# Turning routed rows, gated products and f by transposing DMAs instead of on TensorE, with the down products two slots later

## Chip, core and metric

The kernel runs on one core of one Trainium2 chip. The metric is the device time in microseconds (us) of one execution. Engines are called PE (TensorE), DVE (VectorE), ACT (ScalarE), POOL (GpSimd) and SP (SyncE).

## What is computed

The input x has 2048 rows (4 blocks of 512) of 512 float32 values. A layer norm is followed by a mixer (an up projection, a causal convolution over four rows, SiLU gates, a down projection), an MLP with ReLU, and a residual. A second layer norm gives `f`, and the mixture of experts works on `f`:

```python
probs = softmax(f @ gate_w.T)
_, idx = top_k(probs + gate_b, 6)                 # 6 of 16 experts for each row
for e in experts:                                 # H = 352
    h = silu(f @ W1[e].T + B1[e]) * (f @ W3[e].T + B3[e])
    y += c[:, e, None] * (h @ W2[e].T + B2[e])    # c: probs of the chosen ones, else 0
z = silu(f @ ws1.T + bs1) * (f @ ws3.T + bs3) @ ws2.T + bs2      # shared expert, H = 704
out = x + y + z
```

## The kernel before

Every product is made of three float16 passes (`PASSES`, L38): each operand is a high half plus a low half, and high x high, high x low and low x high are summed in PSUM. Weights are scaled by 64, split into halves by ACT (high) and DVE (low), and the expert weights are stored to DRAM (`e_split`) during the MLP.

TensorE contracts over partitions, so each activation is needed with its features on partitions. The kernel turns it on PE: float32 128x128 transposes into PSUM (`ring`), then a high half by ACT and a low half by DVE.

`plan()` (L61) writes out the order of work by hand; each engine walks the same list of steps. A unit is an up product ("U", L582) with its nonlinearity, and a down product ("D", L593) two units later. The steps ("T", 2, b, h) turn block b of f, two for each block; ("G", b) is the router's gate product, ("P", b) the ranks. "final" (L860) writes f in natural layout into `nat`, and `store_f` (L424) puts it into the DRAM tensor `f_rows`.

The routed rows are packed into 111 slots (`N_SLOTS`) of 128 rows, each of one expert. For slot s:

- POOL (`gather`, L541) picks 128 row numbers and gathers rows of `f_rows` (float32, 256 KB) into one of two buffers `xrow`. It waits until PE has turned the slot that used the buffer.
- PE turns the rows (`slot_rows`, L651, instructions at L655: four transposes). ACT (L826) and DVE (L1213) make the halves `xs`.
- PE computes gate and up (`slot_up`, L658, 24 matmuls at L666, 352 columns). DVE adds the biases (L1223 and L1226), ACT applies SiLU (L831), DVE multiplies (L1230).
- PE turns the result (`slot_hidden`, L671, instructions at L675: three transposes). ACT (L836) and DVE (L1235) make the halves `hid`.
- PE computes the down product (`slot_down`, L678, nine matmuls at L683, 512 columns). ACT scales it out of PSUM (L843) and issues the store to `y_rows` (L848).

PE's loop (L752) has in each turn, for two slots: turn the hidden of s-1, up of s, turn the rows of s+1, down of s-1. ACT's loop is at L936, DVE's at L1354. Each of these engines works strictly in its written order. SP loads expert weights into three buffers (`load_expert`, L437), a buffer being free when the last down product of its expert is done.

After the loop, `tail` holds the shared expert's second half together with 96 output additions: POOL gathers 128 rows of `y_rows` into one of four buffers (L569), DVE adds them with their weights into `acc` (`add_output`, L1240). A few of these already run in the last four slots (`EARLY_ADDS`, L57: nine in all). The first one waits until 106 slots are stored.

## Time and profile before

| | |
|---|---|
| median of three runs | 1697.64 us (1697.23 to 1697.92) |
| profiled execution | 1693.65 us, span 1691.9 us |
| busy | PE 1544.5 us (91%), DVE 901.9 (53%), ACT 582.2 (34%), POOL 331.4 (20%) |
| mean granted TensorE clock | 0.971 of full speed |
| DMA | 238.24 MB, 141 GB/s over the span |
| chain that ended last | PE 57%, DVE 20%, DMA 11%, ACT 6% |

The span runs from the first instruction to the last; the profiled time is 1.75 us longer. The mixer and MLP take the first 715 us or so, the first half of the shared expert lasts until 830 us, the routed slots until about 1543 us, the rest is the tail. "Busy" of PE is the union of matmul records, which overlap each other; what a group of matmuls really takes on PE is read from one start to the next.

### The profile page before, as it was taken

Reading aid. Unit: us, or ns where it says so; the run is one execution under the profiler, and the core shown is the slowest. Engines: PE = TensorE matmul, PEld = TensorE weight load, DVE = VectorE, ACT = ScalarE, POOL = GpSimd, SP = SyncE. Lnnn points to the kernel's source line nnn. Section 1 sums busy time; section 2 is a strip of 40 time slices with the busy share of each in tenths; the row PEclk is TensorE's granted clock in tenths of the full one; section 3 lists DMA queues with packets and bytes.
Section 4 is the critical chain, followed back from the end, with each engine's and each line's share of the span. In section 5 each row is a group of like instructions: output and inputs, shape, how many; then the busy total and the mean of one; then the engine's idle time right before and its main releaser. Section 6 shows DMA issues by size and latency. Waiting matters only on the chain.

```text
span 1691.9 us, 28031 instructions
## 1 busy us (share of the span) xinstructions
PE 1544.5 (91%) x8420; PEld 832.2 (49%) x8421; DVE 901.9 (53%) x1694; ACT 582.2 (34%) x879; POOL 331.4 (20%) x430
## 2 busy tenths in 40 slices
PE   4789999889889898998999999999999999999784
PEld 2344444344334344443566666666666666665331
DVE  6667577655544566666544443444444344445665
ACT  4654455433323343331133333333333333332110
POOL 0000000000000006456111111111111111115664
PEclk9899999999999999999999999999999999999887
DMA  4211010267767675301522424648425222225567
GB/s 142 91 48 50 1 50 14 75 226 254 273 232 242 232 247 196 119 26 62 203 91 87 144 79 152 229 172 303 164 84 199 87 74 87 81 80 164 173 168 229
DMA packets 83103, 238.24 MB, mean 141 GB/s; under 512 B 13108, under 2 KB 14644, under 8 KB 79976
## 3 DMA queue, kind: packets, MB, share of 16 engines
q1 hardware_dynamic: 47336, 153.81, 25.8%
q0 software_dynamic: 19728, 54.59, 11.1%
q10 hardware_dynamic: 15984, 29.11, 4.5%
q8 instruction: 34, 0.56, 0.1%
q14 instruction: 21, 0.17, 0.0%
HBM read 161.79 MB, written 75.68 MB: 140 GB/s over the span
## 4 chain that ended last, share of the span: by engine, by line
PE 57%; DVE 20%; DMA 11%; ACT 6%; issue 3%; POOL 2%; SPq 1%; DVEq 0%; ACTq 0%; POOLq 0%
PE ring L666 24%; PE downs L683 13%; PE ring L582 9%; PE downs L593 6%; DMA staged<-w_moe 5%; DMA rows<-y_rows,out_i 3%; DVE tmp L1025 3%; PE ring L655 3%; DVE moe L980 2%; DVE acc L1303 2%; PE ring L675 2%; DVE weights L980 2%; POOL rows L569 2%; DMA staged<-w_mlp 1%; ACT moe L806 1%
## 5 line engine op out<-in xcount | busy, mean ns | idle before, releaser
L582 PE MATMUL ring<-xt,weights 128*128 128x512 f16 x2048 | 472.6, 383 | 21.4 <-DVE h L1032 9.0
L666 PE MATMUL ring<-weights,moe 128*128 x2664 | 416.1, 313 | 6.3 <-issue 4.4
L593 PE MATMUL downs<-weights,hidden 128*128 128x512 f16 x1408 | 346.8, 397 | 66.8 <-DVE acc L1303 57.9
L582 PEld LDWEIGHTS ring<-xt,weights 128*128 128x128 f16 x2048 | 200.6, 99 | 265.4 <-DVE h L1032 10.9
L666 PEld LDWEIGHTS ring<-weights,moe 128*128 128x128 f16 x2664 | 255.9, 98 | 145.4 <-issue 19.1
L593 PEld LDWEIGHTS downs<-weights,hidden 128*128 128x128 f16 x1408 | 141.5, 101 | 251.3 <-issue 88.2
L532 POOL DMA_INDIRECT token_at<-token_no,table_i x96 | 97.5, 1016 | 703.1 <-DVE table_i L1133 675.1
L683 PE MATMUL downs<-weights,moe 128*128 x999 | 233.7, 379 | 0.0
L1235 DVE TENSOR_TENSOR moe<-ring,moe 128x384 f16<-128x384 f32 x111 | 61.9, 558 | 239.7 <-ACT moe L836 239.7
L831 ACT ACTIVATE moe<-moe 128x352 f32<-128x352 f32 x111 | 55.2, 497 | 280.0 <-DVE moe L1223 280.0
L683 PEld LDWEIGHTS downs<-weights,moe 128*128 128x128 f16 x999 | 97.8, 98 | 93.3 <-issue 0.3
L980 DVE SCALAR_TENSOR_TENSOR moe<-staged,moe 128x1088 f16<-128x1088 f32 (+1 forms) x70 | 87.6, 1262 | 102.4 <-ACT moe L806 102.0
L1223 DVE SCALAR_TENSOR_TENSOR moe<-ring,staged 128x352 f32<-128x352 f32 x111 | 58.3, 525 | 149.1 <-issue 122.8
L549 POOL DMA_INDIRECT rows<-f_rows,tokens_now x111 | 109.9, 990 | 90.1 <-POOL tokens_now L546 86.9
L806 ACT ACTIVATE moe<-staged 128x1088 f16<-128x1088 f32 (+1 forms) x70 | 75.5, 1084 | 142.6 <-DMA staged<-w_moe 131.7
L546 POOL COPY tokens_now<-tokens 128x1 int32 x111 | 20.1, 181 | 495.1 <-PE ring L655 489.6
L569 POOL DMA_INDIRECT rows<-y_rows,out_i x96 | 100.8, 1050 | 57.5 <-DVE acc L1247 37.4
L843 ACT ACTIVATE rows<-downs 128x512 f32<-128x512 f32 x111 | 66.3, 597 | 126.0 <-PE downs L683 126.0
L1247 DVE SCALAR_TENSOR_TENSOR acc<-rows,weight_k,acc 128x512 f32<-128x512 f32 x96 | 69.4, 750 | 44.9 <-DMA rows<-y_rows,out_i 44.8
L1025 DVE SCALAR_TENSOR_TENSOR tmp<-xpad,convp,tmp 128x512 f32<-128x512 f32 x96 | 72.1, 751 | 28.4 <-ACT tmp L885 26.0
L836 ACT ACTIVATE moe<-ring 128x384 f16<-128x384 f32 x111 | 54.4, 490 | 78.3 <-ACT rows L843 77.5
L1213 DVE TENSOR_TENSOR moe<-ring,moe 128x512 f16<-128x512 f32 x111 | 75.9, 684 | 1.5 <-ACT moe L826 1.5
(176 smaller groups left out, 1215.8 us busy)
## 6 DMA issues: line engine op xcount, KB each, us to landing
staged<-w_moe SPq DMA_DIRECT2D x64, 544.0 KB, 5.4
e_split<-moe SPq DMA_DIRECT2D x64, 544.0 KB, 3.7
weights<-e_split SPq DMA_DIRECT2D x16, 2176.0 KB, 8.8
y_rows<-rows ACTq DMA_DIRECT2D x111, 256.0 KB, 2.4
rows<-x SPq DMA_DIRECT2D x8, 1024.0 KB, 5.4
staged<-w_mlp SPq DMA_DIRECT2D x8, 1024.0 KB, 4.7
staged<-w_mix SPq DMA_DIRECT2D x8, 768.0 KB, 5.3
staged<-b_moe SPq DMA_DIRECT2D x16, 352.0 KB, 9.6
```

Of the source, the lines that this page charges most:

```text
L532: pool.indirect_dma_start(token_at, bass.IndirectOffsetOnAxis(ap=table_i[:, b, t, k:k + 1].bitcast(U32), axis=0), token_no[:, b * NT + t:b ...
L549: pool.indirect_dma_start(xrow[:, par, :], None, f_rows, bass.IndirectOffsetOnAxis(ap=tokens_now[:, par:par + 1].bitcast(U32), axis=0)).th ...
L569: pool.indirect_dma_start(got(n), None, y_rows[0:FIRST_SLOTS[k] * SLOT, :], bass.IndirectOffsetOnAxis(ap=out_i[:, b, t, k:k + 1].bitcast(U ...
L582: mm = pe.matmul(ring[:, 2 * slot + m, :], w_of(pw, w0, P), rows_t(px, k), start=(k == 0 and n == 0), stop=(k == KD - 1 and n == 2))
L593: mm = pe.matmul(downs[:, t, :], hidden[:, hslot, ph, c, t * P:(t + 1) * P], w_of(pw, UP + c * D, D), start=(first and c == 0 and n == 0), ...
L666: mm = pe.matmul(ring[:, m, 0:HE], xs[:, par, px, k * P:(k + 1) * P], expert(j, (2 * k + m) * HE, HE, pw), start=(k == 0 and n == 0), stop ...
L683: mm = pe.matmul(downs[:, par, :], hid[:, par, ph, c * P:(c + 1) * P], expert(j, EUP + c * D, D, pw), start=(c == 0 and n == 0), stop=(c = ...
L806: act.activation(dst, staged[:, i % 2, 0:cols], ACT.Copy, scale=WS).then_inc(w_high, 1)
L980: dve.scalar_tensor_tensor(out=low, in0=staged[:, i % 2, 0:cols], scalar=WS, in1=high, op0=ALU.mult, op1=ALU.subtract).then_inc(w_ready, 1)
L1025: ins = dve.scalar_tensor_tensor(out=tmp[:, u % 2, :], in0=xpad[:, u % 2, tap:tap + TB], scalar=convp[:, cc, tap:tap + 1], in1=tmp[:, u % ...
L1213: dve.tensor_tensor(xs[:, par, 1, :], ring[:, 2, :], xs[:, par, 0, :], ALU.subtract).then_inc(r_xs, 1)
L1247: dve.scalar_tensor_tensor(out=acc[:, b, t, :], in0=got(n), scalar=weight_k[:, b, t, k:k + 1], in1=acc[:, b, t, :], op0=ALU.mult, op1=ALU. ...
```

## The change

- `f_rows` holds float16 halves: 512 high then 512 low values for each row (same bytes). In "final" ACT now computes each row block twice: into `nat` (float32) and rounded into `frow` (high half). A new step "low" lets DVE write the low half (one instruction over 2048 values), after which SP stores f. A new step "turn" lets ACT issue four transposing DMAs, [128 rows x 1024] float16 to `xt`, counted by `f_turned`. The PE steps ("T", 2, b, h), with their evacuations by ACT and DVE, are gone.
- Slots: POOL gathers the halves into `xrow`; ACT issues one transposing DMA for each slot, [128 x 1024] float16 into a ring of four `xs` buffers (`x_turned`). DVE multiplies gate and up in natural layout; ACT writes the high half, DVE the low half into `hrow`, and ACT issues a second transposing DMA, [128 x 768], into a ring of four `hid` buffers (`h_turned`). The transposes on PE, and the two evacuations behind each, are gone.
- The down product of slot s follows the up product of s+2 (before: of s+1). The up products alternate between two pairs of PSUM banks. The scaling of the down result moves from ACT to DVE, run three slots later; the store is still issued by ACT.
- Expert weights are loaded in two DMAs: the up part (free once the last up product is read, counted by `e_loaded`) and the down part (`d_loaded`). `slot_down` has a register load and a wait of its own for it.
- `EARLY_ADDS` goes from (0, 0, 4, 5) to (0, 0, 2, 3). The first seven slots (`FIRST`) and the last four are written out; 100 run in loops of four.

```diff
-EARLY_ADDS = (0, 0, 4, 5)
+RING = 4
+FIRST = 7
+EARLY_ADDS = (0, 0, 2, 3)
-        for n, step in enumerate((("T", 2, b, 0), ("T", 2, b, 1), ("G", b), ("P", b))):
+        for n, step in enumerate((("low", b), ("turn", b), ("G", b), ("P", b))):
-    steps += down(ahead - 2) + [("RT", 0)] + down(ahead - 1) + [("RU", 0), ("RT", 1)]
+    steps += down(ahead - 2) + down(ahead - 1)
...
 (POOL)
                 if free is not None:
-                    pool.wait_ge(r_xt, free)
+                    pool.wait_ge(x_turned[free[0]], free[1])
...
 (PE)
+            with pe.Fori(0, LOOPED // RING) as t:
+                for i in range(FIRST, FIRST + RING):
+                    s = t * RING + i
+                    slot_up(s, i, t * 16 + turned(i)[1], t * RING + (i - 1))
+                    slot_down(t * RING + (i - 2), i - 2, t * 16 + turned(i - 2)[1], t * RING + (i - 3))
...
 (ACT)
+            def slot_rows(s, i, landed, free):
+
+                act.wait_ge(rows_loaded[i % 2], landed)
+                if free is not None:
+                    act.wait_ge(r_up, free)
+                act.sem_inc(turning, 1)
+                act.dma_start_transpose(xs[:, i % RING], xrow[:, i % 2, :]).then_inc(x_turned[i % RING], 16)
+            def slot_hidden(s, i, free):
+
+                act.wait_ge(r_h, s + 1)
                 if free is not None:
+                    act.wait_ge(h_turned[(i - 2) % RING], free)
+                act.activation(hrow[:, i % 2, 0:HE], un, ACT.Copy).then_inc(r_hhi, 1)
+            def turn_hidden(s, i, free):
+
+                act.wait_ge(r_hid, s + 1)
+                if free is not None:
+                    act.wait_ge(r_dn, free)
+                act.sem_inc(turning, 1)
+                act.dma_start_transpose(hid[i % RING], hrow[:, i % 2, :]).then_inc(h_turned[i % RING], 16)
+            def slot(s):
+
+                slot_silu(s)
+                if s + 2 < N_SLOTS:
+                    one_rows(s + 2)
+                if s >= 3:
+                    store_slot(s - 3, s - 3)
+                slot_hidden(s, s, turned(s - 2)[1] if s >= 2 else None)
+                turn_hidden(s, s, s - 3 if s >= 4 else None)
+                    elif kind == "turn":
+                        b = step[1]
+                        act.wait_ge(low_ready, b + 1)
+                        for t in range(NT):
+                            act.dma_start_transpose(
+                                xt[:, b].rearrange("p h k n -> p (h k) n")[:, :, t * P:(t + 1) * P],
+                                frow[:, t].rearrange("p h n -> p (h n)")).then_inc(f_turned, 16)
...
 (DVE)
+            def slot_hidden(s, i):
+
+                dve.wait_ge(r_hhi, s + 1)
+                dve.tensor_tensor(hrow[:, i % 2, HP:HP + HE], un, hrow[:, i % 2, 0:HE], ALU.subtract
                                   ).then_inc(r_hid, 1)
+            def slot_sums(s, i, free):
+
+                dve.wait_ge(r_dn, s + 1)
+                if free is not None:
+                    dve.wait_ge(y_stored[i % 2], free)
+                dve.tensor_scalar(yout[:, i % 2, :], downs[:, i % 2, :], 1 / WS, None, ALU.mult).then_inc(r_y, 1)
+            def slot(s):
+
+                if s >= 3:
+                    one_sums(s - 3)
+                slot_up(s, s)
+                slot_hidden(s, s)
```

## Rows read from the trace of the kernel before

**Rows 1.** Busy time by stretch: start:end, length, engines, PE clock, DMA share, GB/s
```profile
core 0: us, PE busy (x) PEld busy (x) DVE busy (x) ACT busy (x) POOL busy (x), PEclk, DMA share, GB/s
560.00:800.00 240.00, 212.32 (x1173) 101.15 (x1172) 154.16 (x485) 84.38 (x98) 93.97 (x93) 0.96 0.43 141
843.00:1524.00 681.00, 675.90 (x4242) 427.94 (x4240) 283.21 (x530) 220.50 (x425) 124.19 (x213) 1.00 0.38 133
1551.00:1692.00 141.00, 96.82 (x408) 41.04 (x405) 87.29 (x126) 14.61 (x23) 87.55 (x83) 0.84 0.63 188
```

**Rows 2.** Timeline of one slot: start, length, engine, line, instructions, idle before
```profile
1002.35 0.98 POOL L549 DMA_INDIRECT rows<-f_rows,tokens_now  x1 [0.79 <-POOL tokens_now L546]
1002.99 0.49 PE L675 MATMUL ring<-ident,h 128*128 128x128 f32 x3
1003.19 0.60 ACT L843 ACTIVATE rows<-downs 128x512 f32<-128x512 f32 x1 [1.26 <-PE downs L683]
1003.32 3.74 PE L666 MATMUL ring<-weights,moe 128*128 x24
1003.96 0.34 ACTq L848 DMA_DIRECT2D y_rows<-rows  x1
1004.66 0.49 ACT L836 ACTIVATE moe<-ring 128x384 f16<-128x384 f32 x1 [0.87 <-ACT rows L843]
1005.19 0.56 DVE L1235 TENSOR_TENSOR moe<-ring,moe 128x384 f16<-128x384 f32 x1 [2.51 <-ACT moe L836]
1006.90 0.60 PE L655 MATMUL ring<-ident,rows 128*128 128x128 f32 x4
1006.96 0.52 DVE L1223 SCALAR_TENSOR_TENSOR moe<-ring,staged 128x352 f32<-128x352 f32 x1 [1.21 <-issue]
1007.34 2.11 PE L683 MATMUL downs<-weights,moe 128*128 x9
1009.28 0.49 PE L675 MATMUL ring<-ident,h 128*128 128x128 f32 x3
```

**Rows 3.** One line's instructions (L843): durations ns, first and last start
```profile
L843 ACT ACTIVATE rows<-downs x111: 597/597/598, 842.9 to 1550.9; 128x512 f32<-128x512 f32 x111
```

**Rows 4.** Waits, 900 to 1500: who for whom, total us, times, longest
```profile
POOL tokens_now L546 <- PE ring L655: 412.4, 93, 4.8
DVE moe L1223 <- issue: 106.4, 80, 1.5
PE ring L666 <- issue: 3.2, 14, 0.4
```

**Rows 5.** DMA issues: issuing queue, count, KB each, median us to landing
```profile
y_rows<-rows ACTq DMA_DIRECT2D x111, 256.0 KB, 2.4
weights<-e_split SPq DMA_DIRECT2D x16, 2176.0 KB, 8.8
staged<-b_moe SPq DMA_DIRECT2D x16, 352.0 KB, 9.6
rows<-f_rows,tokens_now POOLq DMA_INDIRECT x111, 3.4
```

**Rows 6.** Groups of instructions: busy us, mean ns, idle before
```profile
L831 ACT ACTIVATE moe<-moe 128x352 f32<-128x352 f32 x111 | 55.2, 497 | 280.0 <-DVE moe L1223 280.0
L1230 DVE TENSOR_TENSOR h<-h,moe 128x352 f32<-128x352 f32 x111 | 58.3, 525 | 16.4 <-ACT moe L831 14.4
L788 ACT ACTIVATE rows<-acc,small 128x512 f32<-128x512 f32 x16 | 11.7, 801 | 2.0 <-DVE small L997 2.0
L1271 DVE TENSOR_TENSOR acc<-acc,rows 128x2048 f32<-128x2048 f32 x4 | 9.1, 2281 | 0.0
```

**Rows 7.** Lines L611 and xt, 560 to 800: PE transposes of f and their evacuations
```profile
L611 PE MATMUL ring<-ident,rows x64: 272/273/473, 582.3 to 743.2; 128*128 128x128 f32 x64
  DVE xt L1277: 15.3, 4
L870 ACT ACTIVATE xt<-ring x8: 1001/1005/1006, 585.0 to 743.6; 128x1024 f16<-128x1024 f32 x8
L1277 DVE TENSOR_TENSOR xt<-ring,xt x8: 1210/1218/1225, 586.7 to 744.6; 128x1024 f16<-128x1024 f32 x8
```

**Rows 8.** Timeline of ACT, 631 to 650, and of PE there
```profile
631.24 1.00 ACT L900 ACTIVATE hidden<-ring 128x1024 f16<-128x1024 f32 x1
646.00 1.11 ACT L806 ACTIVATE moe<-staged 128x1088 f16<-128x1088 f32 x1 [11.39 <-DMA staged<-w_moe]
649.70 1.97 PE L611 MATMUL ring<-ident,rows 128*128 128x128 f32 x8 [5.54 <-DVE xt L1277]
```

**Rows 9.** Chain that ended last around the first slots: start, length, what
```profile
790.85 4.09 PE downs L593 x12
800.13 2.59 PE downs L593 x12
830.81 3.60 PE ring L666 x24
```

**Rows 10.** The tail: gathers of y_rows, their first and last start, and waits after 1551
```profile
L569 POOL DMA_INDIRECT rows<-y_rows,out_i x96: 940/962/1409, 1524.2 to 1681.2; - x96
DVE acc L1247 <- DMA rows<-y_rows,out_i: 42.8, 48, 2.8
POOL rows L569 <- DVE acc L1247: 28.0, 29, 3.6
1537.50 1.21 POOL L569 DMA_INDIRECT rows<-y_rows,out_i  x1 [8.07 <-DVE acc L1247]
```

More of the change, by code:

```diff
@@ L275, in layer @@
         e_loaded = sem("e_loaded")
+        d_loaded = sem("d_loaded")
         b_loaded = sem("b_loaded")
         y_stored = [sem(f"y_stored{i}") for i in range(2)]
-        r_xt = sem("r_xt")
-        r_xhi = sem("r_xhi")
-        r_xs = sem("r_xs")
+        x_turned = [sem(f"x_turned{i}") for i in range(RING)]
+        h_turned = [sem(f"h_turned{i}") for i in range(RING)]
+        f_turned = sem("f_turned")
+        low_ready = sem("low_ready")
+        turning = sem("turning")
         r_gate = sem("r_gate")
@@ L327, in layer, with turned @@
         dve_step = sem("dve_step")
+        def turned(s):
+            return s % RING, 16 * (s // RING + 1)
         def got(n):
@@ L449, in load_expert @@
                                         max_val=N_SLOTS)
-                    sp.wait_ge(r_dn, end)
+                    sp.wait_ge(r_un, end)
                 if j:
@@ L488, in _ @@
                     load_x(step[1] + 1)
-                elif kind == "final":
+                elif kind == "low":
                     store_f(step[1])
@@ L554, in _ @@
             pool.wait_ge(stored, 16 * NB)
-            gather(0, 0, None)
-            gather(1, 1, None)
-            with pool.Fori(0, (N_SLOTS - 3) // 2) as t:
-                for par in range(2):
-                    gather(t * 2 + (2 + par), par, t * 2 + (1 + par))
-            gather(N_SLOTS - 1, 0, N_SLOTS - 2)
+            pool.wait_ge(f_turned, 16 * NT * NB)
+            for s in range(FIRST):
+                gather(s, s % 2, turned(s - 2) if s >= 2 else None)
+            with pool.Fori(0, LOOPED // RING) as t:
+                for i in range(FIRST, FIRST + RING):
+                    which, least = turned(i - 2)
+                    gather(t * RING + i, i % 2, (which, t * 16 + least))
+            for s in range(FIRST + LOOPED, N_SLOTS):
+                gather(s, s % 2, turned(s - 2))
             for n in range(NB * NT * TOP):
@@ L649, in slot_buffer, with slot_loads, slot_up @@
                 return pe.value_load(slot_row[0:1, bass.ds(s * TABLE + 2, 1)], min_val=0, max_val=EBUFS - 1)
-            def slot_rows(s, par, landed):
-                pe.wait_ge(rows_loaded[par], landed)
-                for k in range(KD):
-                    tr = pe.transpose(ring[:, 2, k * P:(k + 1) * P], xrow[:, par, k * P:(k + 1) * P], ident[:])
-                tr.then_inc(r_xt, 1)
-            def slot_up(s, par, j):
-                loads = pe.value_load(slot_row[0:1, bass.ds(s * TABLE + 1, 1)], min_val=1, max_val=E)
+            def slot_loads(s):
+                return pe.value_load(slot_row[0:1, bass.ds(s * TABLE + 1, 1)], min_val=1, max_val=E)
+            def slot_up(s, i, x_landed, free):
+                j, loads = slot_buffer(s), slot_loads(s)
                 pe.wait_ge(e_loaded, loads * 16)
-                pe.wait_ge(r_xs, s + 1)
+                pe.wait_ge(x_turned[i % RING], x_landed)
+                if free is not None:
+                    pe.wait_ge(r_un, free)
                 for m, done in enumerate((r_gate, r_up)):
@@ L669, in slot_up, with slot_down @@
                     mm.then_inc(done, 1)
-            def slot_hidden(s):
-                pe.wait_ge(r_h, s + 1)
-                for c in range(3):
-                    tr = pe.transpose(ring[:, 3, c * P:(c + 1) * P], un[:, c * P:(c + 1) * P], ident[:])
-                tr.then_inc(r_ht, 1)
-            def slot_down(s, par, j):
-                pe.wait_ge(r_hid, s + 1)
+            def slot_down(s, i, h_landed, free):
+                j, loads = slot_buffer(s), slot_loads(s)
+                pe.wait_ge(d_loaded, loads * 16)
+                pe.wait_ge(h_turned[i % RING], h_landed)
+                if free is not None:
+                    pe.wait_ge(r_y, free)
                 for c in range(3):
                     for n, (ph, pw) in enumerate(PASSES):
-                        mm = pe.matmul(downs[:, par, :], hid[:, par, ph, c * P:(c + 1) * P],
+                        mm = pe.matmul(downs[:, i % 2, :], hid[i % RING][:, ph * 3 + c, :],
                                        expert(j, EUP + c * D, D, pw), start=(c == 0 and n == 0),
```

236 lines of the change are left out of this document (108 added, 128 removed).

## The prediction

> **What bounds the kernel now.** I read the stretches first: from 843 to 1524 us PE is busy 675.90 of 681 us at full granted clock, ACT only 220.50 and DVE 283.21 [rows 1]. So the routed slots run at PE's pace. Their pitch is read from L843, which runs once for each slot: 111 starts from 842.9 to 1550.9 are 708.0/110 = 6.44 us each [rows 3]. The timeline of one slot shows what PE does in it, from start to start [rows 2]: turn the hidden 1002.99 to 1003.32 = 0.33 us, up products 1003.32 to 1006.90 = 3.58, turn the rows 1006.90 to 1007.34 = 0.44, down products 1007.34 to 1009.28 = 1.94. Together 6.29; the other 0.15 of the mean pitch is small issue gaps. The transposes cost 0.77 us a slot. After the slots the tail is different: DVE waits for gathers of y_rows (42.8 us) and POOL for DVE (28.0) [rows 10], with PE busy 96.82 of 141 us [rows 1].
>
> **Removed from PE in the slots.** 111 x 0.77 = 85 us, if PE stays the bound. Pitch then 6.44 - 0.77 = 5.67 us. PE loads four registers a slot instead of two; its waits on "issue" before the up products are 3.2 us in 600 [rows 4], since its sequencer runs ahead, so I cost this at nothing, and at up to 0.2 us a slot were the cover gone.
>
> **Does the rest keep up at 5.67?** The new ring of work goes ACT and DVE, each in its written order. Links by rows: ACT high half (0.49, L836) [rows 2]; DVE low half (0.56, L1235) [rows 2]; then in parallel ACT issues the turn of the hidden (Th), while DVE scales the down sums (0.60, taken from ACT's L843) [rows 3], loads two registers and writes the gate sum (1.21 of issue gap plus 0.52) [rows 2]; then SiLU 0.50 [rows 6]; then ACT issues the turn of the rows (Tx), then the store (0.34, with up to 0.36 behind it) [rows 2], then the next high half. If nothing overlaps and Th is small: 0.49 + 0.56 + 0.60 + 1.21 + 0.52 + 0.50 + 0.5 + 0.1 of semaphores = 4.5, plus Tx. If DVE's register loads run under its two earlier instructions and ACT's sequencer issues while its datapath still works on the SiLU, about 1.1 us less: 3.4 + Tx. Th is free up to about 1.7 us, beyond which it adds in full. DVE's multiply (0.53) [rows 6] lies under Tx and the store.
>
> **Tx and Th are shown by no row.** Low end: the plain 256 KB DMA on the same queue, 0.34 us to issue [rows 2]. High end: POOL's indirect DMA of 128 rows takes 0.98 us [rows 2]; the turned rows consist of 128 x 8 pieces of 128 values, and eight times 0.98 is 7.8 us. I take 1.6 us for the rows and three quarters, 1.2, for the hidden: nearer to the low end in kind (ACT's own hardware queue, regular pattern), between them in the number of pieces. The ring then needs 5.0 to 6.1 us, around PE's 5.67. I take a pitch of 5.75: PE-bound in most slots, with small slips.
>
> The nearest row is the plain store: 256 KB issued in 0.34 us [rows 2]. The Trainium skill (Advanced Engine Details and Errata, "X-Bar Transpose (TRN2)") says transposing DMAs are as fast as regular ones; by that rule the ring needs under 5 us and the time would be PE's floor, the rival "PE alone" below. Against the change speaks another page of the Trainium skill (DMA: Bandwidth & Descriptors, in its section on the accelerated HWDGE, a table whose first column is for earlier generations), which gives 262,144 sequencer cycles for 8,192 SBUF-to-SBUF tiles, 32 a tile. With tiles of 16 x 128 values and 1.2 GHz (the tile by its section "DMA Transpose (X-bar)", the clock by Advanced Engine Details and Errata, "Clock Domains") an estimate is 1.7 us for 64 tiles plus some 0.5 to start. No row here shows either.
>
> **Latency.** The down product comes two slots later, so from the end of an up product to its down product PE has 2 x 5.67 = 11.3 us. The chain needs DVE, ACT, DVE, ACT, DVE (about 2.9 us), the issue (1.2) and a landing; 256 KB land in 2.4 us on this queue [rows 5]: 6.5 us, hidden. The row side is tighter: two `xrow` buffers, so gather, landing, turn and landing of slot s must fit in two slots. POOL's pick and gap 1.0, landing 3.4 [rows 5], Tx 1.6, landing 2.4, some 0.8 of waiting for ACT's place in its order: 9.2 of 11.5 us. Before, POOL waited 412.4 us in 93 slots here [rows 4], 4.4 a slot; that cover shrinks to about 2.3 for two slots. The 16 expert loads of 2176 KB landing in 8.8 us [rows 5], now in two parts, can hold up a gather or a turn behind them; 16 x 0.5 us = 8 us at worst, contained in the slip of 0.08 a slot (9 us).
>
> **Slots in sum.** 110 x (6.44 - 5.75) = -76 us. The first slots: before, the first up product starts at 830.81 right behind the last down product [rows 9]. Now ACT must first end its list, then issue, and the first down product waits for a chain of 8 us with 3.6 us of an extra up product to cover some of it. +3 us.
>
> **f.** 64 transposes leave PE [rows 7]: 64 x 0.11 (0.44 for four) = -7 us. PE also waited 15.3 us on the evacuations in four places [rows 7], but the longest, 5.54 us, goes back to ACT waiting 11.39 us for expert pieces [rows 8]; that wait stays late, and G or the next unit's ReLU meets it. ACT: 16 x 0.80 more in "final" [rows 6] against 8 x 1.0 of evacuations gone [rows 7]; DVE 4 x 2.3 (a 2048-wide instruction, [rows 6]) against 8 x 1.2 gone. ACT issues four turns in a row, 6.4 us at Tx = 1.6, in front of its ReLU and splits; a ReLU has about one unit (10.4 us) of slack. SP's store waits for "low", some 5 us later than before, and the weight loads are queued behind it on SP; ACT's splits wait for these. Between -15 and +15; I take -4.
>
> **Tail.** The down of slot 105 is stored about two slots later, so nine early additions become five. The 96 gathers run from 1524.2 to 1681.2, 1.65 us each, of which 8.07 in one hold-up [rows 10]; four more behind the slots are 4 x 1.55 = +6 us. This part is set by gathers and DVE, so nothing covers it.
>
> **Sum.** -76 + 3 - 4 + 6 = -71 us. On the profiled execution, 1693.65 (span 1691.9) becomes 1623; the median of the runs shown is 4 us higher, so 1697.64 - 71 = 1626.6, given as 1626.
>
> **The rivals.**
> PE alone (chance 0.22): Tx under 1.1, pitch 5.60 to 5.67, f at -10. -85 + 3 - 10 + 6 = -86 us: 1611.
> The forecast, with ACT's issues just keeping up, pitch 5.7 to 6.2 (chance 0.34): own range 1615 to 1680.
> ACT's issue time takes PE's place (chance 0.30, slower): the same ring with Tx above 1.9 without overlap, or 3.0 with it, is above 6.44. At Tx 2.5 and Th 1.9 it is 4.5 + 2.5 + 0.2 = 7.2, or +84 us, with 9 for fill and tail: 1790. At Tx 4 and Th 3, Th adds 1.3: 9.8 without overlap and 8.7 with it, +250 to +370 us: 1950 to 2070. For it: ACT was busy 220.50 of 681 us only because it issued one cheap DMA a slot [rows 1]. Against it: 3 us of ACT a slot are free. The skill's 32 cycles a tile is this rival at its near edge; by the page's estimate of 2.2 us the ring is 6.7 and the time 1736.
> The round trip of the row buffers (chance 0.12, slower): the transposing DMA's landing, not its issue. The pitch is half of (5.2 + turn from issue to landing), and passes 6.44 at 7.7 us. For it: pieces land slowly in one row, 352 KB of b_moe in 9.6 us [rows 5]; at that rate 256 KB take 7.0 us beyond the issue, and both turns (448 KB) 12.2 us of queue a slot. Pitch 6.9 to 12: 1750 to 2300. PE's idle gaps would then bring the clock down as well: behind 7.8 us of idle twelve down products took 4.09 us, otherwise 2.59 [rows 9].
> The transposes were no bound after all, gain and loss cancel (chance 0.02): 1697, hardly, since PE is full there.
>
> **Chances and range.** By over 0.2% (3.4 us, about what a measurement of this kernel can tell from no change) faster: 0.56; within it 0.02; slower 0.42. The likeliest case's own range is 1615 to 1680. To hold 8 in 10 the range starts at 1602 (PE's floor with a better f part) and must take in the nearer half of the slower cases: up to 1920.
>
> **What would show it.** In the profile after: the up products 24 apart by about 3.58 and the down by 1.94, with no transposes between; the pitch of the stores, 5.75; DMA issue on ACT's queue, 1.6 and 1.2 us. If PE waits for `h_turned` or `x_turned`, and these come right behind a long issue on ACT, the second rival holds; if issues are short and landings long, with POOL waiting for the turn, the round trip. The forecast falls most easily with Tx: 1 us more on it costs up to 110 us. It would also be wrong if f's turns stopped ACT's ReLU for long between 600 and 750 us.

## The result and the profile after

The changed kernel takes 1827.68 us (median of 4 runs, 1825.66 to 1831.22) beside 1697.43 for the kernel before on the same chip: the ratio is 1.0772, 95% interval [1.0755, 1.0790]. It is slower by 7.7%, where 1626 us, faster by 71 us, was forecast. The profiled execution has a span of 1825.6 us, 133.7 more than the 1691.9 of before.

Where the 133.7 us are is read from one instruction that each slot has once on DVE, the gate sum (L1223 before, L1249 after). The first starts at 833.4 us before and at 874.4 after: +41.0. From there 110 pitches, 6.428 us in the mean before and 7.163 after: +80.9. From the last one to the end of the span it is 151.4 us before and 163.3 after: +11.9. All three parts grew, and the one that was to shrink by 76 us grew by 81.

Busy time by stretch, after (the columns are those of [rows 1]):
```profile
core 0: us, PE busy (x) PEld busy (x) DVE busy (x) ACT busy (x) POOL busy (x), PEclk, DMA share, GB/s
560.00:800.00 240.00, 179.84 (x949) 80.09 (x948) 125.83 (x356) 82.59 (x99) 72.01 (x67) 0.89 0.52 150
860.00:1640.00 780.00, 640.26 (x3568) 346.56 (x3566) 296.27 (x546) 107.59 (x216) 126.68 (x216) 0.97 0.76 185
1700.00:1826.00 126.00, 76.51 (x326) 32.64 (x323) 74.56 (x107) 11.62 (x18) 75.21 (x72) 0.82 0.63 186
```
In the slots PE was full before (99%, [rows 1]); now it is busy 640 of 780 us, and no other engine is near full. DMA's share has doubled, 0.38 to 0.76. In the stretch of f PE lost 32 us of 212, and its granted clock fell from 0.96 to 0.89.

One steady slot after, late in the loop (compare [rows 2]):
```profile
1454.47 1.62 PEld L705 LDWEIGHTS downs<-weights,hidden 128*128 128x128 f16 x9 [0.50 <-issue]
1454.47 2.11 PE L705 MATMUL downs<-weights,hidden 128*128 x9
1454.98 0.37 ACTq L860 DMA_DIRECT2D y_rows<-rows  x1
1455.68 0.50 ACT L855 ACTIVATE xpad<-h 128x352 f16<-128x352 f32 x1 [1.94 <-DVE h L1258]
1456.86 1.24 ACTq L868 DMA_TRANSPOSE hidden<-xpad  x1
1457.44 3.40 PEld L691 LDWEIGHTS ring<-weights,moe 128*128 128x128 f16 x24 [1.34 <-issue]
1457.44 3.75 PE L691 MATMUL ring<-weights,moe 128*128 x24 [0.86 <-issue]
1459.55 0.53 DVE L1249 SCALAR_TENSOR_TENSOR sil<-ring,staged 128x352 f32<-128x352 f32 x1 [2.22 <-PE ring L691]
1460.11 0.50 ACT L848 ACTIVATE sil<-sil 128x352 f32<-128x352 f32 x1 [3.94 <-DVE sil L1249]
1460.42 1.25 ACTq L843 DMA_TRANSPOSE moe<-rows  x1
```
The transposes are gone and both turning DMAs issue in 1.25 us. DVE waits for PE and ACT for DVE, so the ring is fast enough. PE itself stands idle for 0.86 us ahead of the up products, and its weight loads for 1.34, with nothing to wait for that the profile knows ("issue"). The waits between 900 and 1600 say the same for the whole loop:
```profile
engine line waited for: us in total, times, longest us
POOL tokens_now L565 <- DMA moe<-rows: 506.5, 96, 17.8
ACT sil L848 <- DVE sil L1249: 352.0, 93, 4.5
DVE sil L1249 <- PE ring L691: 183.7, 91, 2.7
PE ring L691 <- issue: 89.1, 88, 3.3
PE ring L691 <- DMA moe<-rows: 13.3, 4, 8.2
```
PE's "issue" ahead of the up products was 3.2 us in 600 before [rows 4] and is 89.1 in 700 now.

The DMA queues over the whole span: packets, MB, share of the 16 engines' time, first before, then after (q10 is ACT's queue):
```profile
q10 hardware_dynamic: 15984, 29.11, 4.5%
```
```profile
q10 hardware_dynamic: 238896, 84.25, 21.9%
```
and what one turn takes, with its landing (line of the rows, then of the hidden, then of f):
```profile
L843 ACTq DMA_TRANSPOSE moe<-rows x111: 1247/1249/7656, 866.8 to 1650.1; - x111
DMA to landing us min/median/max: 3.0/3.1/17.0
L868 ACTq DMA_TRANSPOSE hidden<-xpad x111: 1227/1246/5888, 877.8 to 1666.3; - x111
DMA to landing us min/median/max: 2.8/2.8/18.6
L909 ACTq DMA_TRANSPOSE xt<-rows x16: 1407/2070/9824, 601.2 to 786.3; - x16
```
The median turn is cheap, the longest is six times as dear, and those of f cost 2.07 us to issue. The pitches of after show the same two levels: their median is 6.86 us, and 8 slots take more than 8 us, together 46 us above the median. Those 8 lie in stretches in which an expert load is under way; one of them is the second pitch of all, 15.1 us, where the weights of the shared expert are loaded too.

So there are four suspects: the register loads of PE (steady pitch), the turning DMAs beside the expert loads (long slots), f's turns on ACT (late start), and the tail.

### The profile page after: what moved, and what is told of

Its sections match the earlier page's. It is cut to its first block, busy times and chain, and to the rows that moved or that the text cites. A ratio compares the mean times of both kernels' runs of the same rounds, so it can differ in the third digit from the quotient of the medians.

```text
span 1825.6 us, 27334 instructions
## 1 busy us (share of the span) xinstructions
PE 1494.8 (82%) x7579; PEld 735.1 (40%) x7580; DVE 906.9 (50%) x1691; ACT 464.6 (25%) x665; POOL 336.0 (18%) x430
## 2 busy tenths in 40 slices
DMA packets 312422, 293.47 MB, mean 161 GB/s; under 512 B 236276, under 2 KB 237812, under 8 KB 311336
## 3 DMA queue, kind: packets, MB, share of 16 engines
q10 hardware_dynamic: 238896, 84.25, 21.9%
## 4 chain that ended last, share of the span: by engine, by line
PE 44%; DVE 19%; DMA 16%; issue 9%; ACT 7%; ACTq 2%; POOL 1%; SPq 1%; POOLq 0%; DVEq 0%
PE ring L691 20%; PE downs L705 11%; PE ring L604 8%; PE downs L615 5%; DMA staged<-w_moe 5%; DMA moe<-rows 3%; DMA rows<-y_rows,out_i 3%; DVE tmp L1055 3%; DVE moe L1010 2%; DVE acc L1349 2%; ACTq L909 2%; DMA rows<-f_rows,tokens_now 2%; DVE weights L1010 2%; POOL rows L591 1%; ACT moe L820 1%
## 5 line engine op out<-in xcount | busy, mean ns | idle before, releaser
L691 PE MATMUL ring<-weights,moe 128*128 x2664 | 425.5, 317 | 122.3 <-issue 108.5
L604 PE MATMUL ring<-xt,weights 128*128 128x512 f16 x2048 | 477.9, 386 | 15.6 <-DVE h L1062 9.2
L705 PE MATMUL downs<-weights,hidden 128*128 x999 | 239.4, 386 | 20.3 <-DMA weights<-e_split 8.7
L615 PEld LDWEIGHTS downs<-weights,hidden 128*128 128x128 f16 x1408 | 142.0, 102 | 277.0 <-issue 91.2
L1249 DVE SCALAR_TENSOR_TENSOR sil<-ring,staged 128x352 f32<-128x352 f32 x111 | 58.2, 524 | 220.1 <-PE ring L691 210.6
L848 ACT ACTIVATE sil<-sil 128x352 f32<-128x352 f32 x111 | 55.1, 497 | 437.0 <-DVE sil L1249 404.6
L705 PEld LDWEIGHTS downs<-weights,hidden 128*128 128x128 f16 x999 | 98.0, 99 | 137.7 <-issue 53.5
L1254 DVE SCALAR_TENSOR_TENSOR h<-ring,staged 128x352 f32<-128x352 f32 x111 | 58.1, 524 | 129.7 <-PE ring L691 129.7
L1263 DVE TENSOR_TENSOR xpad<-h,xpad 128x352 f16<-128x352 f32 x111 | 58.3, 525 | 122.6 <-ACT xpad L855 122.6
L855 ACT ACTIVATE xpad<-h 128x352 f16<-128x352 f32 x111 | 55.1, 497 | 251.1 <-DVE h L1258 184.0
L1334 DVE SCALAR_TENSOR_TENSOR hidden<-ring,hidden 128x1024 f16<-128x1024 f32 x32 | 39.1, 1221 | 82.7 <-ACT hidden L946 82.6
```

The lines of the kernel that those rows point to most:

```text
L604: mm = pe.matmul(ring[:, 2 * slot + m, :], w_of(pw, w0, P), rows_t(px, k), start=(k == 0 and n == 0), stop=(k == KD - 1 and n == 2))
L615: mm = pe.matmul(downs[:, t, :], hidden[:, hslot, ph, c, t * P:(t + 1) * P], w_of(pw, UP + c * D, D), start=(first and c == 0 and n == 0), ...
L691: mm = pe.matmul(ring[:, i % 2 * 2 + m, 0:HE], xs[:, i % RING, px * KD + k, :], expert(j, (2 * k + m) * HE, HE, pw), start=(k == 0 and n = ...
L705: mm = pe.matmul(downs[:, i % 2, :], hid[i % RING][:, ph * 3 + c, :], expert(j, EUP + c * D, D, pw), start=(c == 0 and n == 0), stop=(c == ...
L1263: dve.tensor_tensor(hrow[:, i % 2, HP:HP + HE], un, hrow[:, i % 2, 0:HE], ALU.subtract).then_inc(r_hid, 1)
```

## The experiments

All slot figures below come from the starts of the gate sum in the profiled execution: first start, mean and median pitch, slots over 8 us and their sum above the median. Each form was profiled once, and some of these executions were quicker than the form's median, by 18 us in keep and keep_fpe; differences of a few us between two profiles are no more than hints. Each ratio is against executions of the kernel before that were measured together with that form. In every form that turns both rows and hidden by DMA the second pitch, 14 to 16 us, is one of the slots over 8 us, 8 to 10 us of the sum; light and light_loads4 leave it as it is.

| kernel | us, median | profiled, us | ratio, 95% interval | first | mean | median | over 8 us |
|---|---|---|---|---|---|---|---|
| before | 1697.43 | 1693.65 | 1 | 833.4 | 6.43 | 6.39 | 0 |
| after | 1827.68 | 1827.34 | 1.0772 [1.0755, 1.0790] | 874.4 | 7.16 | 6.86 | 8, 46 us |
| keep | 1745.45 | 1726.93 | 1.0311 [1.0263, 1.0359] | 874.2 | 6.30 | 5.65 | 15, 71 us |
| fpe | 1797.96 | 1787.56 | 1.0614 [1.0571, 1.0656] | 853.3 | 7.02 | 6.83 | 8, 33 us |
| keep_fpe | 1724.67 | 1706.75 | 1.0189 [1.0140, 1.0238] | 856.0 | 6.29 | 5.68 | 15, 65 us |
| keep_fpe2 | 1706.81 | 1704.08 | 1.0071 [1.0047, 1.0095] | 851.7 | 6.29 | 5.59 | 11, 62 us |
| light | 1669.08 | 1675.41 | 0.9830 [0.9803, 0.9857] | 879.5 | 5.78 | 5.65 | 2, 12 us |
| light_loads4 | 1789.25 | 1788.92 | 1.0550 [1.0518, 1.0581] | 876.4 | 6.82 | 6.83 | 1, 9 us |
| b_loads | 1719.73 | 1712.51 | 1.0142 [1.0108, 1.0177] | 830.1 | 6.64 | 6.64 | 0 |
| b_keep | 1696.85 | 1696.44 | 1.0000 [0.9986, 1.0013] | 834.2 | 6.45 | 6.45 | 1, 2 us |
| b_adds | 1700.71 | 1700.57 | 1.0037 [1.0023, 1.0051] | 834.7 | 6.42 | 6.43 | 1, 2 us |
| half | 1726.33 | 1722.71 | 1.0178 [1.0139, 1.0218] | 852.5 | 6.43 | 5.86 | 11, 56 us |
| half_deep | 1695.66 | 1695.48 | 0.9996 [0.9973, 1.0019] | 852.0 | 6.18 | 5.86 | 6, 31 us |
| keep_deep | 1708.33 | 1713.35 | not given | 852.4 | 6.35 | 5.58 | 13, 79 us |
| half_late | 1689.52 | 1681.04 | 0.9950 [0.9925, 0.9976] | 846.0 | 6.11 | 5.86 | 7, 29 us |

**keep: two register loads a slot in place of four.** PE carries both values of a slot from the up to the down product, over the loop's edge in four registers.
```diff
-                j, loads = slot_buffer(s), slot_loads(s)      # slot_down
+                j, loads = kept                               # as slot_up had them
```


> The changed kernel, but PE keeps the buffer number and load count of a slot in registers from its up to its down product, so two register loads a slot instead of four. Theory S (PE's sequencer is the bound of the slots: each load takes it about 0.8 us, and no instruction is queued behind to cover them): the steady pitch falls from 6.85 to about 5.65 us (array time 5.52 and a small gap) and the time to about 1700. Rival A (the ring of ACT and DVE with its two DMA issues holds the pitch): pitch stays at 6.8, time at 1825 to 1830. Rival D (landing of the transposing DMAs): the same, no change.


Measured: median pitch 6.86 to 5.65 us, as expected; the time falls by 82 us, to 1745.45 and not to 1700. PE in a steady stretch:
```profile
1482.48 2.10 PE L706 MATMUL downs<-weights,hidden 128*128 x9
1484.42 3.74 PE L691 MATMUL ring<-weights,moe 128*128 x24
1488.00 2.11 PE L706 MATMUL downs<-weights,hidden 128*128 x9
1489.95 3.29 PE L691 MATMUL ring<-weights,moe 128*128 x21
```
Up and down products now stand end to end, 5.53 us apart, as the prediction wanted them. Two register loads on PE cost 1.21 us a slot.

The trace also keeps the records of PE's sequencer: its register loads, its checks, and the address arithmetic ahead of the matmuls. They show why. In after, one load takes 0.31 us in the median (0.29 to 0.97), and with its address arithmetic and check it holds the sequencer for 0.78. From 1322.7 to 1595.5 us, 40 slots, the sequencer never pauses for more than 0.12 us between two of these (0.05 to 0.1 us between two is usual in the kernel before too): its 42 to 43 instructions a slot fill the whole pitch of 6.82 us. In the kernel before, with 35 to 36, pauses of over 0.15 us add up to 1.33 us of the 6.42 a slot. So in after the pitch is the sequencer's own time, and PE's array, which needs 5.53, waits for it.

But the long slots went from 8 to 15: of the 133 us that the median promises, the mean of the profiled execution gives 95.

**fpe: f turned on PE again.** The halves of f in f_rows stay, the 16 turns of f go.
```diff
-        for n, step in enumerate((("low", b), ("turn", b), ("G", b), ("P", b))):
+        for n, step in enumerate((("T", 2, b, 0), ("T", 2, b, 1), ("G", b), ("P", b))):
+        before[last + 3].insert(0, ("low", b))
```


> The changed kernel, but f is turned on PE as before (f_rows still in float16 halves, so ACT's second pass and DVE's low half stay). Theory F (ACT issuing four turns in a row, 9 to 15 us a block, holds up its ReLU and PE): the start of the first up product goes from 871.4 back to 831 to 838 us, time 1787 to 1795; the slots keep their pitch. Rival (the second pass in final and the later store of f cost it): start stays above 860, time 1820.


Measured: the slots start 21 us earlier, at 853.3 and not at 831 to 838, and the time is 30 us less. The turns on ACT are half of the later start. What went is seen in after, on ACT and on PE:
```profile
601.20 9.26 ACTq L909 DMA_TRANSPOSE xt<-rows  x4
610.56 1.02 ACT L946 ACTIVATE hidden<-ring 128x1024 f16<-128x1024 f32 x1 [8.26 <-issue]
665.79 16.08 ACTq L909 DMA_TRANSPOSE xt<-rows  x4
681.97 1.02 ACT L946 ACTIVATE hidden<-ring 128x1024 f16<-128x1024 f32 x1 [15.07 <-issue]
```
```profile
612.62 1.43 PE L742 MATMUL ring<-gate,xt 128*128 128x16 f16 x48 [11.96 <-issue]
684.32 1.43 PE L742 MATMUL ring<-gate,xt 128*128 128x16 f16 x48 [12.71 <-DVE hidden L1334]
685.60 7.31 PE L604 MATMUL ring<-xt,weights 128*128 128x512 f16 x24
```
Four turns in a row hold ACT for 9.3 us in one block and 16.1 in the next (8.0 in the other two), with a ReLU behind them. PE waits 12.0 and 12.7 us, and 24 matmuls that take 5.34 otherwise take 7.3 behind such a wait.

**keep_fpe: both.**
```diff
-                j, loads = slot_buffer(s), slot_loads(s)
+                j, loads = kept
-        for n, step in enumerate((("low", b), ("turn", b), ("G", b), ("P", b))):
+        for n, step in enumerate((("T", 2, b, 0), ("T", 2, b, 1), ("G", b), ("P", b))):
```


> Both: registers kept, and f turned on PE. If the two causes are independent, the gains add: about 1827 - 125 - 38 = 1665, so clearly faster than the kernel before. If ACT's ring is the next bound it stops at a pitch of about 6.2: 1720.


Measured 1724.67, and not 1665: the two gains as measured add (82 and 30 us alone, 103 together), but each was smaller than expected. It is 1.9% slower than the kernel before. The start at 856.0 and the long slots remain.

**keep_fpe2: PE released after the first pass over f.** In keep_fpe, PE's transposes of f wait for final_ready, which came after ACT's second pass (the high half for f_rows).
```diff
-                        centered(acc[:, b], nat)
+                        centered(acc[:, b], nat).then_inc(final_ready, 1)
-                        ins.then_inc(final_ready, 1)        # after the second pass
+                        ins.then_inc(frow_ready, 1)         # DVE's low half waits for this
```


> keep_fpe, with PE's transposes of f released after ACT's first pass (nat), before the second pass to the float16 half. In fpe the idle gaps ahead of these transposes are 6.0, 4.0, 5.7, 3.3 and 2.4 us, with the clock down behind them, where the kernel before had 1.5, 1.2, 5.5, 0.5. Theory G (the second pass on the path): start of the up products from 856 to 842 to 848, time 8 to 14 us less than keep_fpe. Rival (the later store of f on SP and the weight loads behind it): no change.


Measured: the first gate sum 4 us earlier, at 851.7 and not at 842 to 848; the ratio falls to 1.0071. (The profiled executions differ by 2.7 us only; the medians, 18 apart, rest on 4 runs of keep_fpe that lie between 1707 and 1737.) The waits ahead of the transposes shrank from 6.0 to 3.2 us and from 4.0 to 1.2, and came back behind them: the second pass now stands in front of the ReLU (3.8 to 4.3 us).

**light and light_loads4: expert loads cut to a sixteenth.** From the fourth expert on, the loads leave out fifteen sixteenths of the weights, and the products use what was in the buffer; so these two forms tell of time alone. light has keep's registers, light_loads4 has after's four loads.
```diff
+                up_to, down_to = (EUP, ECOLS) if j < EBUFS else (EUP // 16, EUP + (ECOLS - EUP) // 16)
-                sp.dma_start(halves[:, :, 0:EUP], split[:, :, 0:EUP]).then_inc(e_loaded, 16)
+                sp.dma_start(halves[:, :, 0:up_to], split[:, :, 0:up_to]).then_inc(e_loaded, 16)
```


> The kernel with kept registers (keep), with the loads of the 4th to 16th expert cut to a sixteenth of their columns (later experts then use left-over weights). Keep still has 15 slots of 8 to 15 us, 71 us over the steady 5.65, in stretches where the DMA share reads 1.02. Theory C (the 16 DMA engines are full when an expert load meets the transposing DMAs; their issue on ACT then takes up to 6.5 us): the long slots go, mean pitch 5.7 instead of 6.30, time about 1665 to 1680. Rival R (round trip of the two row buffers, or ACT's issue by itself): the long slots stay, 1725 to 1750.

> The changed kernel (four register loads a slot) with the same cut of expert loads. If S and C are separate causes, the steady pitch stays 6.8 and only the eight long slots go: 1827 - 45 = about 1780. If the transposing DMAs' contention also made the steady pitch (register loads slowed by DMA traffic, say), the steady pitch falls as well and the time goes below 1760.


Measured: in light the long slots fall from 15 to 2 and their sum from 71 to 12 us, of which 9.5 are the second pitch. Its mean pitch is 5.78, where the prediction had 5.75, and at 1669.08 it is the only form with both turns by DMA whose ratio is below 1. In light_loads4 the long slots go as well (two runs, 1789.25, where 1780 was expected), while its median stays at 6.83: PE ahead of the up products waits 79.8 us on "issue" in 600. The two causes are separate. Together they explain the slots: from after to light the mean pitch falls by 1.38 us, 152 us over 110 pitches, of 157 that the slots missed their forecast by.

**b_loads: the kernel before with four loads a slot.** Table, buffer and a wait for the load ahead of the down products.
```diff
+                j = slot_buffer(s)                            # slot_down
+                loads = pe.value_load(slot_row[0:1, bass.ds(s * TABLE + 1, 1)], min_val=1, max_val=E)
+                pe.wait_ge(e_loaded, loads * 16)
```


> The kernel before with two more register loads a slot on PE (buffer number and load count again ahead of each down product). Theory S: the sequencer, so far just covered by the array, becomes the bound: pitch from 6.43 to 6.8 to 7.0, time 1740 to 1760. Rival (loads run ahead under the queued matmuls, as the forecast had it): no change, 1697.


The expectation counts two loads more; it is one and a half, since the kernel before has two in each slot and one more for every two slots, at the loop's start (139 and 93 load records in 600 us, 2.5 a slot). Measured: 22 to 24 us more (1.0142), 0.21 us a slot and not 0.4 to 0.6: the sign is right, the size half. The small issue gaps ahead of the up products are 0.3 to 0.5 us:
```profile
1005.43 0.49 PE L675 MATMUL ring<-ident,h 128*128 128x128 f32 x3
1006.25 3.75 PE L666 MATMUL ring<-weights,moe 128*128 x24 [0.33 <-issue]
1009.84 0.60 PE L655 MATMUL ring<-ident,rows 128*128 128x128 f32 x4
1010.27 2.11 PE L686 MATMUL downs<-weights,moe 128*128 x9
```
Here too the sequencer never pauses for more than 0.12 us (40 slots from 1229.0 to 1493.9), and its instructions take 6.62 us a slot, nearly what they take in after. What differs is the array's time: 6.4 us a slot with the transposes, 5.6 without. So four loads a slot cost 0.21 us in one kernel and 1.21 in the other, and the pitch is the longer of two sums, the sequencer's and the array's.

**b_keep: the kernel before with one load less in two slots.**
```diff
-                before = slot_buffer(t * 2)
+                before = pe.snap(kept, min_val=0, max_val=EBUFS - 1)
```


> The kernel before, with the buffer number carried over the loop's back edge in a register: one register load less in every two slots on PE. Theory S says that the kernel before has 0.1 to 0.15 us a slot of it uncovered at the back edge: pitch 6.43 to 6.35 to 6.40, time 4 to 9 us less (0.2 to 0.5%). Rival (all covered by the array): the same.


Measured 1.0000 [0.9986, 1.0013]: nothing. Before, the loads were covered, as [rows 4] said; the sequencer's pauses only grow, from 1.33 to 1.67 us a slot.

**half: the hidden turned on PE again, the rows by DMA.** Six f16 transposes into a free PSUM bank, one copy by ACT; on top of keep_fpe2.
```diff
+                for c in range(6):
+                    tr = pe.transpose(out[:, c * P:(c + 1) * P], hrow[:, i % 2, c * P:(c + 1) * P], ident16[:])
-                act.dma_start_transpose(hid[i % RING], hrow[:, i % 2, :]).then_inc(h_turned[i % RING], 16)
+                act.activation(hid[i % RING].rearrange("p c n -> p (c n)"),
+                               downs[:, 2 + i % 2, :].bitcast(F16)[:, 0:2 * HP], ACT.Copy).then_inc(h_copied, 1)
```


> keep_fpe2 with the hidden turned on PE again: six f16 transposes of 128x128 into a free PSUM bank between up and down products, one copy by ACT (768 columns) in place of the transposing DMA; the rows stay with DMA. Theory (DMA engines full): 192 of 448 KB turned in each slot leave the queue, so slots of over 8 us fall from 11 to 15 to under 5 and their excess from 62 us to under 20 (-42 us), while PE gains some 0.35 us a slot (+38 us); pitch median 5.95 to 6.05; with keep_fpe2 at 1707 that is 1695 to 1710. Rival (the long slots come from the expert loads and their place in the order of waits alone, whatever is turned beside them): excess stays near 60, mean pitch 6.55 to 6.65, 1735 to 1750. Second rival (f16 transposes and a copy that ACT must place in its ring cost more than the old way): median above 6.4.


Measured: 1726.33 us; median 5.86, a little better than thought, but 11 long slots with 56 us: the theory that the turned bytes alone make them fell. The first of them in the loop, without PE's weight loads:
```profile
1072.54 2.60 ACTq L882 DMA_TRANSPOSE moe<-rows  x1
1076.20 0.54 SPq L474 DMA_DIRECT2D weights<-e_split  x1
1076.93 0.55 SPq L475 DMA_DIRECT2D staged<-b_moe  x1
1082.13 2.23 PE L692 MATMUL ring<-weights,moe 128*128 x7 [7.73 <-DMA moe<-rows]
1082.14 0.18 POOL L569 COPY tokens_now<-tokens 128x1 int32 x1 [17.05 <-DMA moe<-rows]
```
A turn issued at 1072.5 lands at 1082.1, 9.6 us later (median 3.6), beside an expert load. Until then POOL may not gather into that row buffer, and PE has no rows. That is the prediction's rival of the round trip of two row buffers, but only in the stretches of the loads.

**half_deep and keep_deep: four row buffers, turns three slots ahead.**
```diff
-        xrow = rows[:, 0, 0:2] ...
+        xrow = [rows[:, i // 2, i % 2].bitcast(F16) for i in range(RING)]
-                    which, least = turned(i - 2)              # POOL
+                    which, least = turned(i - RING)
-                if s + 2 < N_SLOTS:                           # ACT
-                    one_rows(s + 2)
+                if s + 3 < N_SLOTS:
+                    one_rows(s + 3)
```


> half with four row buffers in place of two (the gather of slot s waits for the turn of slot s - 4, not s - 2) and the turn of the rows issued three slots ahead in place of two; nothing less is computed or moved. In half the slots of over 8 us stayed (11, 56 us of excess) though 43% of the turned bytes were gone; in the first of them PE waits 7.7 us for a turn that was issued 9.6 us earlier, beside an expert load, and POOL waits 17.1 us to gather. Theory (the round trip of the two row buffers, stretched by the expert loads): with twice the buffers and one slot more of lead the long slots fall to under 4 and the excess to under 20 us; the median stays 5.9, time 1726 - 40 = 1680 to 1695. Rival (the DMA engines have no time left in these stretches, so more room only puts the waits elsewhere): excess stays over 45 us, 1720 to 1730.

> keep_fpe2 (rows and hidden both turned by DMA) with the same four row buffers and three slots of lead. Theory of the round trip: as for half_deep, long slots mostly go, 1707 - 45 = 1655 to 1675. Rival (no DMA time left: the share is 1.02 with both turns and a load under way): long slots stay here while they go in half_deep, excess over 45 us, 1700 to 1710; the two kernels then separate what the buffers cost from what the bytes cost.


Measured: half_deep is 31 us faster than half, long slots 11 to 6 and their sum 56 to 31 us, between the two expectations; it equals the kernel before. Buffers and lead were changed together, so the gain belongs to both. keep_deep shows no gain over keep_fpe2 in its median (1708.33 and 1706.81): 13 long slots, 79 us. But its six runs lie between 1677.36 and 1733.69, which allows no ratio, and the one that was profiled (1713.35) is not the quick one; what the quick one looks like no trace shows. From 1050 to 1250 us (columns of [rows 1]), first before, then keep_fpe2, half, half_deep and keep_deep:
```profile
1050.00:1250.00 200.00, 198.25 (x1247) 125.61 (x1245) 83.06 (x156) 64.37 (x124) 36.48 (x62) 1.00 0.55 203
```
```profile
1050.00:1250.00 200.00, 162.30 (x868) 88.81 (x866) 70.50 (x133) 26.48 (x54) 30.52 (x53) 0.89 0.98 252
```
```profile
1050.00:1250.00 200.00, 168.87 (x1044) 98.25 (x1043) 72.20 (x133) 45.63 (x81) 31.69 (x54) 0.94 0.88 235
```
```profile
1050.00:1250.00 200.00, 184.10 (x1184) 108.33 (x1183) 82.22 (x152) 51.85 (x92) 35.44 (x61) 0.97 0.88 243
```
```profile
1050.00:1250.00 200.00, 145.49 (x796) 79.57 (x794) 65.00 (x121) 24.35 (x49) 29.06 (x50) 0.89 1.05 244
```
With rows and hidden turned, the DMA share reads 0.98 to 1.05 (it counts the time that packets took, their waits among it, so it can pass 1), and the profiled keep_deep has PE busy for 17 us less than keep_fpe2. With the rows alone it reads 0.88, and buffers and lead bring PE 15 us in these 200. That the long slots come with the expert loads is shown by light. That late landings against too few buffers are a part is shown by half_deep. That DMA time is used up where both are turned is a reading of the share: it fits keep_deep's one profile, but light, almost without long slots, reads 0.86 here, hardly below half's 0.88, so the share by itself doesn't tell.

**half_late: ACT's second pass over f moved behind the second next unit**, on top of half_deep.
```diff
-        before[last + 3].insert(0, ("low", b))
+        after[last + 4].append(("low", b))
-                            ins = act.activation(frow[:, t, 0, :], acc[:, b, t, :], ACT.Identity,
-                                                 scale=small[:, 2, t:t + 1], bias=small[:, 3, t:t + 1])
+                            ins = act.activation(frow[:, t, 0, :], nat[:, t, :], ACT.Copy)
```


> half_deep with the second pass over f (its high half for the rows) and the low half moved on ACT and DVE from right behind f to behind the second next unit, read from nat; the same work in another place. Theory (the rest of the later start is this pass in front of the ReLU: PE waits 3.83, 3.90, 3.90 and 4.35 us for the hidden at 586, 640, 701 and 749 us, with slowed matmuls behind it, where before it waited 1.0 to 1.5): the first gate sum comes 8 to 14 us earlier than 852, at 838 to 844, and the time is 1681 to 1688, below the kernel before. Rival (ACT and DVE have no room there either, so the wait moves to a later unit): 850 to 853, 1694 to 1697.


Measured: first gate sum at 846.0, 6 us earlier and not 8 to 14; 1689.52 us, ratio 0.9950 [0.9925, 0.9976]. Of the four waits of 3.8 to 4.4 us three went and the last fell to 1.5; one ahead of the transposes of f rose from 1.5 to 3.2, and two of 5.6 and 5.8 us came ahead of P at 624 and 685 us, so part of the gain was given back:
```profile
623.81 0.21 PE L773 MATMUL ring<-mask,before 128*128 128x64 f16 x1 [5.58 <-DVE prior L1167]
684.75 0.21 PE L773 MATMUL ring<-mask,before 128*128 128x64 f16 x1 [5.84 <-DVE prior L1167]
```
This is the only complete form that is faster than both kernels, than the one before by 0.5% and than the changed one by 7.6%.

**b_adds: the kernel before with the early additions of after.**
```diff
-EARLY_ADDS = (0, 0, 4, 5)
+EARLY_ADDS = (0, 0, 2, 3)
```


> The kernel before with EARLY_ADDS (0, 0, 2, 3) in place of (0, 0, 4, 5): the gathered rows of four additions come behind the slots, as in the changed kernel, and nothing else. The prediction's tail step: four more gathers at 1.55 us, +6 us: 1703. Rival (the tail has cover, or PE's 97 us of shared units set it): 0 to +2 us. Were the whole +12 us of the tail after from this: 1709.


Measured +0.37% [0.23, 0.51], 6 us: the tail's term as forecast. From the last gate sum to the end it is 157.6 us, where before had 151.4.

## Why the prediction was wrong

**What bounds the kernel, and what the transposes are worth: right.** PE was the bound, and with the loads kept, the steady pitch is 5.65 us (keep), inside the 5.60 to 5.67 of the rival "PE alone". Of the 85 us, 81 are there at the median pitch (6.39 to 5.65), and 71 in light's mean.

**The step that failed: PE's register loads.** The slots missed their forecast by 157 us, of the 202 between 1626 and the time. "PE loads four registers a slot instead of two ... so I cost this at nothing, and at up to 0.2 us a slot were the cover gone." They cost 1.21 us a slot (after against keep), 133 us at the median pitch, more than the transposes saved. The row was read rightly (3.2 us of "issue" in 600 [rows 4]; b_keep confirms that the loads cost nothing there), and the step from it was not. That PE hardly waits says that the cover is enough, and not how much of it there is. The trace of the kernel before had that too: its sequencer pauses for 1.33 us a slot. The change shortens the array's time by 0.77 and adds one and a half loads a slot (before had two and a half, not two) of 0.78 us each, 1.17; together 1.94, more than the 1.33. By these figures, an estimate, the sequencer needs 6.42 - 1.33 + 1.17 = 6.3 us a slot, above the array's 5.67; measured it was 6.8, since other instructions come with the loads (seven more a slot in all) and a fifth of the loads take over 0.5 us. Nor was the bound of 0.2 us drawn from any row; [rows 2] had one for two loads on another engine, DVE's 1.21 us of issue gap. The Trainium skill (DMA: Bandwidth & Descriptors, "Latency and other measured facts") gives a `tensor_load` floor of some 600 ns. The trace doesn't agree: a load on PE takes 0.31 us in the median and 0.29 at least, and only with what is issued around it 0.78.

**ACT's ring: right in time, not the bound.** Tx was taken as 1.6 and measured 1.25 at the median, Th 1.2 and 1.25. In the steady slots of after, ACT and DVE wait for PE. The large rival (0.30, ACT's issue time) didn't happen outside f and the load stretches. The 32 cycles a tile that the Trainium skill (DMA: Bandwidth & Descriptors, the table on the accelerated HWDGE) gives, 2.2 us by the prediction's estimate, is not seen in the slots: 256 KB and 192 KB both issue in 1.25 us.

**Contention with the expert loads: "16 x 0.5 us = 8 us at worst" was wrong.** 46 us in after, 62 to 71 once PE is faster, of which 8 to 10 are the second pitch. Two things were missed. The share of the DMA engines was read (0.38 in the slots [rows 1]) but not summed with what was added: 55.1 MB more on q10 took 21.9% of 1825.6 less 4.5% of 1691.9, 324 us of all 16 engines, 5.9 us a MB, where that queue took 76 us for 29.1 MB before, 2.6 a MB (a share is the time that packets took, their waits among it). And latencies were added up at their median (3.4, 2.4), where the two buffers must bear the longest (17.0). The Trainium skill (Advanced Engine Details and Errata, "X-Bar Transpose (TRN2)") has transposing DMAs as fast as regular ones; the trace doesn't agree in issue (1.25 against 0.37 us) nor in engine time (2.3 times a byte), and is nearer to it in the median landing (3.1 against 2.4 us [rows 5]).

**f: -4 forecast (-15 to +15), and the slots started 41 us later.** Of these 21 are the turns on ACT (fpe). The second pass is 4 more (keep_fpe2) and 6 (half_late, at 846.0), as single profiles show it; the last 12.6 to 833.4 no run takes away, and they stay open. (The steps don't add up to the last microsecond: keep_fpe starts 2.7 us later than fpe.) The prediction saw the four issues in a row (6.4 us) but held a ReLU's slack of one unit against them. The issues took 8.0 to 16.1 us, in a stretch where SP's weight loads run too, and PE waited 12.0, 12.7 and 7.8 us behind three of the four. The prediction had named this as a sign of being wrong, without a price. "+3" for the first slots was too low as well: the second pitch is 15.1 us and was 7.9.

**Tail: +6 forecast, +11.9 found.** b_adds gives 6 of it, as worked out. The rest, some 6 us, does not come with the down products standing two slots behind as such: keep, keep_fpe, keep_fpe2 and light have them there too, and take 157.7 to 158.6 us from the last gate sum on, as b_adds does, where after has 163.3. With four loads fpe and light_loads4 have 160, but so has keep_deep with two (160.5), and the forms with the hidden on PE have 161 to 162. So what the rest is stays open.

That 1827.68 lies inside the range of 1602 to 1920 is luck: its slower half was there for late issue (0.30) and for the round trip (0.12) over the whole loop, and what came was PE's own sequencer, which had no rival at all. The round trip came only beside the expert loads.

## What to carry to other kernels

When work is taken off an engine whose sequencer also loads registers, add up both sides for the loop after the change: what the array has to do, and what the sequencer has to issue. In before, b_loads, after and keep the pitch is close to the longer of the two. A sequencer that nobody waits for before the change has only its pauses to give, and these can be read from the trace. A value that a later step needs again is kept in a register. Before moving bytes to DMA, add the engines' time for the new form to the share of the busiest stretch, and not of the mean, and give a ring of buffers slack for the longest landing. Issues in a row on a compute engine's queue are a block in front of what stands behind them in that engine's order.

## What the runs showed of the hardware beyond that

A transposing DMA of 256 KB on ACT's queue issues in 1.25 us and lands after 3.0 us at best; one of 192 KB takes the same 1.25 us to issue and 2.8 to land. It makes packets under 512 B: 236276 over the span where the kernel before had 13108. Beside expert loads the issue itself stretches, to 7.66 us, and holds the engine that issues it. Where PE was busy for 145 of 200 us (keep_deep, 1050 to 1250), the mean granted clock reads 0.89; in the same stretch of the kernel before, with 198 of 200, it reads 1.00. PE's sequencer takes some 0.78 us for one register load with its arithmetic and check, of which the load itself is 0.31; of the loads 21% take over 0.5 us in after and 25% in keep, but 2% in the kernel before and 7% in b_loads.
